# Values 0 and 1 and the gates ahead of k's transpose in every pass; rotations on VectorE, squares on ScalarE

## The edit

In passes 1 to 7 the products of values 0 and 1 and of the gates move ahead of k's transpose on TensorE, and the two copies of values 0 and 1 move ahead of the building of the q heads on ScalarE; the two matmuls of `keep_busy` at that place go. The two adds of the rotations move from GpSimd to VectorE. The squares of raw move from VectorE to ScalarE, which takes them from PSUM ahead of its copy of raw. The product of the gate with raw moves from GpSimd to VectorE and no longer waits for the variance; GpSimd keeps the power and one multiplication.

```diff
--- before.py
+++ after.py
@@ -87,14 +87,13 @@
 
 
 PASS = """
-        raw3 hT gatedT2 q qrot k krot oproj2 gatedT3 oproj3 kT mod vg0 vg1 vg2 vg3 score00
+        raw3 hT gatedT2 q qrot k krot oproj2 gatedT3 oproj3 vg0 vg1 mod kT vg2 vg3 score00
         score01 score02 score03 score10 score11 score12 raw0 score13 state0 rows2 score20 score21
         score22 state1 score23 raw1 score30 score31 score32 score33 gatedT0 state2 raw2
         oproj0 gatedT1 oproj1
         """.split()
 LATE = [f"raw{T - 1}", "rows2"] + [f"{name}{t}" for t in (T - 2, T - 1) for name in ("gatedT", "oproj")]
-FIRST_PASS = " ".join(PASS).replace("kT mod vg0 vg1 vg2", "vg0 vg1 mod kT vg2").split()
-FILLS = [(i - (name in LATE), name) for i in range(B + 1) for name in (PASS if i else FIRST_PASS) if 0 <= i - (name in LATE) < B]
+FILLS = [(i - (name in LATE), name) for i in range(B + 1) for name in PASS if 0 <= i - (name in LATE) < B]
 FILL = {use: k for k, use in enumerate(FILLS)}
 
 
@@ -184,7 +183,7 @@
         raw, raw_sq = sb("raw", [P, 2, NH, VC]), sb("raw_sq", [P, NH, VC])
         sum_sq, head_eps, head_rstd = (sb(n, [P, NH]) for n in ("sum_sq", "head_eps", "head_rstd"))
         head_var = sb("head_var", [P, 2, NH])
-        gate_rstd, gated, gatedT = sb("gate_rstd", [P, 2, NH, HD]), sb("gated", [P, 2, NH, HD]), sb("gatedT", [P, VH, P])
+        gate_raw, gated, gatedT = sb("gate_raw", [P, 2, NH, HD]), sb("gated", [P, 2, NH, HD]), sb("gatedT", [P, VH, P])
         gates_abs, gates_sign, gates = sb("gates_abs", [P, 2, D]), sb("gates_sign", [P, 2, D]), sb("gates", [P, 2, D])
         gate_ffn = sb("gate_ffn", [P, B, D])
         ow_gated, ob_gated = sb("ow_gated", [P, VH, D]), sb("ob_gated", [P, D])
@@ -231,6 +230,7 @@
             sem, ("c_spread", "ln1_step", "rstd1_ready", "n_ready", "qk_ready", "heads_ready"))
         gates_step, gates_ready, ow_ready, ob_step, x_bias_ready = map(
             sem, ("gates_step", "gates_ready", "ow_ready", "ob_step", "x_bias_ready"))
+        squares_ready, products_ready = sem("squares_ready"), sem("products_ready")
         out_full, outT_ready, norm_step, head_var_ready, pool_norm_step, gated_ready, state_ready = map(
             sem, ("out_full", "outT_ready", "norm_step", "head_var_ready", "pool_norm_step", "gated_ready", "state_ready"))
         ln2_step, rstd2_ready, n2_ready, h2T_full, h2T_ready, logits_full, logits_read = map(
@@ -281,7 +281,7 @@
         def back(g):
             return rows_back[g % 2], 16 * TOP * T * (g // 2 + 1)
 
-        LN_STEPS, NORM_STEPS = 5, 2
+        LN_STEPS = 5
         GATED_AT, TAIL_AT, LOGITS_AT, RANK_AT = 5, 8, 8, 11
 
 
@@ -676,18 +676,12 @@
                     keep_busy(i, 4, 1)
                     out_project(b, T - 1)
                 tile_steps(i, 5)
+                values_and_gates(i, 0)
+                values_and_gates(i, 1)
+                gate_products(i)
                 if i == 0:
-                    values_and_gates(i, 0)
-                    values_and_gates(i, 1)
-                    gate_products(i)
                     shift_and_scale(1)
-                    transpose_k(i)
-                else:
-                    keep_busy(i, 5, 2)
-                    transpose_k(i)
-                    gate_products(i)
-                    values_and_gates(i, 0)
-                    values_and_gates(i, 1)
+                transpose_k(i)
                 values_and_gates(i, 2)
                 tile_steps(i, 6)
                 if b is not None:
@@ -810,7 +804,7 @@
             def take_values(i, t):
 
                 if t == 0 and i > 0:
-                    act.wait_ge(gated_ready, i * T)
+                    act.wait_ge(products_ready, i * T)
                 act.wait_ge(turn_full, filled_at(i, f"vg{t}"))
                 ps = bank(i, f"vg{t}")
                 act.copy(v_sb[:, t, :, 0:HD], ps[:, 0:VD].rearrange("p (h e) -> p h e", h=NH))
@@ -843,9 +837,12 @@
                 act.wait_ge(turn_full, filled_at(i, f"raw{t}"))
 
                 if t >= 2 or i > 0:
-                    act.wait_ge(gated_ready, i * T + t - 1)
-                act.copy(raw[:, t % 2], bank(i, f"raw{t}")[:].rearrange("p (h c) -> p h c", h=NH)[:, :, 0:VC])\
-                   .then_inc(read, 1)
+                    act.wait_ge(products_ready, i * T + t - 1)
+                ps = bank(i, f"raw{t}")[:].rearrange("p (h c) -> p h c", h=NH)[:, :, 0:VC]
+                if i * T + t:
+                    act.wait_ge(head_var_ready, i * T + t)
+                act.activation(raw_sq[:], ps, ACT.Square).then_inc(squares_ready, 1)
+                act.copy(raw[:, t % 2], ps).then_inc(read, 1)
 
             def copy_out(i, t):
                 act.wait_ge(out_full, i * T + t + 1)
@@ -926,18 +923,15 @@
                     copy_gated(b, T - 1)
                 tile_steps(i, 4)
                 tile_steps(i, 5)
-                if b is None:
-                    take_values(i, 0)
-                    take_values(i, 1)
+                take_values(i, 0)
+                take_values(i, 1)
                 part_heads(i)
                 copy_k(i)
                 if b is not None:
                     norm2_apply(b)
-                    take_values(i, 0)
                 tile_steps(i, 6)
                 if b is not None:
                     tail_norm_T(b)
-                    take_values(i, 1)
                 take_values(i, 2)
                 take_values(i, 3)
                 tile_steps(i, 7)
@@ -1049,6 +1043,14 @@
                                          scalar=weight("qkb")[:, n:n + 1], in1=table(("cosq", "sinq", "cosk", "sink")[n]),
                                          op0=ALU.add, op1=ALU.mult).then_inc(read, 1)
 
+            def add_rotated(i, n):
+
+                if i > 0:
+                    dve.wait_ge(out_full, i * T)
+                to, a, b, last = ((qT, q_cos, q_sin, "qrot"), (kT, k_cos, k_sin, "krot"))[n]
+                dve.wait_ge(reader(last), read_at(i, last))
+                dve.tensor_tensor(to[:], a[:], b[:], ALU.add).then_inc(qk_ready, 1)
+
             def take_gates(i):
 
                 dve.wait_ge(turn_full, filled_at(i, "mod"))
@@ -1081,16 +1083,19 @@
 
             def head_variance(i, t):
 
-                dve.wait_ge(reader(f"raw{t}"), read_at(i, f"raw{t}"))
-                if t or i > 0:
-                    dve.wait_ge(head_var_ready, i * T + t)
-                dve.tensor_tensor(raw_sq[:], raw[:, t % 2], raw[:, t % 2], ALU.mult).then_inc(norm_step, 1)
-                dve.wait_ge(norm_step, i * (T * NORM_STEPS) + t * NORM_STEPS + 1)
+                dve.wait_ge(squares_ready, i * T + t + 1)
                 dve.tensor_reduce(sum_sq[:], raw_sq[:, :, 0:HD], AX.X, ALU.add)
                 dve.tensor_scalar(head_eps[:], raw_sq[:, :, HD], 1.0, LN_EPS, ALU.max, ALU.mult).then_inc(norm_step, 1)
-                dve.wait_ge(norm_step, i * (T * NORM_STEPS) + t * NORM_STEPS + 2)
+                dve.wait_ge(norm_step, i * T + t + 1)
                 dve.scalar_tensor_tensor(out=head_var[:, t % 2], in0=sum_sq[:], scalar=1.0 / HD, in1=head_eps[:],
                                          op0=ALU.mult, op1=ALU.add).then_inc(head_var_ready, 1)
+
+                dve.wait_ge(reader(f"raw{t}"), read_at(i, f"raw{t}"))
+                dve.wait_ge(reader(f"vg{t}"), read_at(i, f"vg{t}"))
+                if i * T + t >= 2:
+                    dve.wait_ge(gated_ready, i * T + t - 1)
+                dve.tensor_tensor(gate_raw[:, t % 2], silu_g[:, t, :].rearrange("p (h e) -> p h e", h=NH),
+                                  raw[:, t % 2, :, 0:HD], ALU.mult).then_inc(products_ready, 1)
 
             def add_state(i, t):
 
@@ -1311,9 +1316,11 @@
                 rotate(i, "q")
                 tile_steps(i, 2)
                 rotate(i, "qrot")
+                add_rotated(i, 0)
                 tile_steps(i, 3)
                 rotate(i, "k")
                 rotate(i, "krot")
+                add_rotated(i, 1)
                 if b is not None:
                     residual(b, T - 2)
                 tile_steps(i, 4)
@@ -1427,15 +1434,6 @@
 
         @block.gpsimd
         def _(pool):
-            def add_rotated(i, n):
-
-                if i > 0:
-                    pool.wait_ge(out_full, i * T)
-                to, a, b, names = ((qT, q_cos, q_sin, ("q", "qrot")), (kT, k_cos, k_sin, ("k", "krot")))[n]
-                for name in names:
-                    pool.wait_ge(reader(name), read_at(i, name))
-                pool.tensor_tensor(to[:], a[:], b[:], ALU.add).then_inc(qk_ready, 1)
-
             def gate_output(i):
 
                 if i == 0:
@@ -1463,17 +1461,16 @@
             def gate_tile(i, t):
 
                 pool.wait_ge(head_var_ready, i * T + t + 1)
-                pool.wait_ge(reader(f"vg{t}"), read_at(i, f"vg{t}"))
-                base = 2 * t
+                if i * T + t:
+                    pool.wait_ge(gated_ready, i * T + t)
```

(11 more changed lines are left out.)

## What the kernel has to compute

```python
h = layernorm(x) * (1 + ca) + sa                # sa, ca, ga, sb, cb, gb from silu(c) @ wmod; ga, gb bounded away from 0
qr, kr = rotate(h @ q_w + q_b), rotate((h @ k_w + k_b) * SCALING)   # x * cos + swapped(x) * sin
qk = (qr @ kr.T) * mask                         # causal decay, by head
out = (qk / clip(abs(qk.sum(-1)), 1)) @ (h @ v_w + v_b)
out = (out - out.mean()) / sqrt(out.var() + 1e-5)                   # over the 16 features of each head
x = x + ga * ((silu(h @ g_w + g_b) * out) @ o_w + o_b)
h = layernorm(x) * (1 + cb) + sb                # second norm, then the router
x = x + gb * sum over the row's top 2 experts of weight * (silu(h @ w1.T) * (h @ w3.T)) @ w2.T
```

## Where the time went without the edit

| what | before |
|---|---|
| median of 3 runs | 562.73 us (562.41 to 564.85) |
| the profiled execution's own time, and its span | 561.91 us, 560.1 us |
| granted TensorE clock, mean | 0.98 |
| TensorE busy | 498.6 us (89%) |
| GpSimd busy | 323.5 us (58%) |
| VectorE busy | 313.3 us (56%) |
| ScalarE busy | 251.8 us (45%) |
| chain that ended last, by engine | PE 60%, POOL 15%, issue 8%, DVE 6%, ACT 6%, DMA 3% |

### Its profile

The page is one execution under the profiler, slowest core; times in us unless marked ns, Lnnn a source line. Parts: engine busy times, 40 slices in busy tenths (PEclk is TensorE's granted clock), DMA queues, the critical chain, the costliest instruction groups (busy, mean ns, idle before and its releaser), DMA issues.

```text
span 560.1 us, 11009 instructions
## 1 busy us (share of the span) xinstructions
PE 498.6 (89%) x3395; PEld 315.4 (56%) x3395; DVE 313.3 (56%) x1046; ACT 251.8 (45%) x699; POOL 323.5 (58%) x305
## 2 busy tenths in 40 slices
PE   4999998889998998998989998999899988999930
PEld 2466565545664666565645665566566656666620
DVE  4465587366645875665548745564477533533322
ACT  2403511363446335414563457347633465667620
POOL 3338638823562477788524765625657884772752
PEclk9999999999999999999999999999999998999985
DMA  6380121230002000131110201311031124454331
GB/s 213 90 336 0 41 90 56 55 127 2 1 25 89 25 29 25 51 99 34 36 32 8 71 20 38 96 45 43 0 81 39 35 73 118 109 161 133 96 101 42
DMA packets 42437, 38.75 MB, mean 69 GB/s; under 512 B 3472, under 2 KB 37392, under 8 KB 42128
## 3 DMA queue, kind: packets, MB, share of 16 engines
q1 hardware_dynamic: 38288, 29.64, 17.2%
q0 software_dynamic: 4096, 8.43, 5.2%
HBM read 18.70 MB, written 19.35 MB: 68 GB/s over the span
## 4 chain that ended last, share of the span: by engine, by line
PE 60%; POOL 15%; issue 8%; DVE 6%; ACT 6%; DMA 3%; POOLq 0%; ACTq 0%; DVEq 0%
PE bank L484 11%; PE bank L610 10%; PE bank L636 6%; PE bank L514 4%; POOL head_rstd L1468 4%; POOL rows L1485 4%; PE bank L443 4%; POOL y_back L1505 3%; PE bank L653 3%; PE bank L508 3%; PE bank L628 3%; PE bank L467 3%; PE bank L529 2%; ACT q_heads L807 2%; PE bank L545 2%
## 5 line engine op out<-in xcount | busy, mean ns | idle before, releaser
L1468 POOL TENSOR_TENSOR head_rstd<-head_var,minus_half 128x16 f32<-128x16 f32 x32 | 93.2, 2912 | 119.9 <-DVE head_var L1092 119.8
L1077 DVE TENSOR_TENSOR probs<-bank,tab 128x512 f32<-128x512 f32 x128 | 82.4, 686 | 42.6 <-PE bank L514 22.3
L610 PE MATMUL bank<-w_sb,xT 128*128 x198 | 102.9, 601 | 0.0
L1254 DVE TENSOR_TENSOR act_sb<-silu_h,bank 128x256 f32<-128x256 f32 x99 | 41.3, 418 | 81.4 <-ACT silu_h L894 76.2
L484 PE MATMUL bank<-q_heads,kT 32*128 32x512 f32 x256 | 83.8, 638 | 0.7 <-ACT k_rows L821 0.3
L1505 POOL DMA_INDIRECT y_back<-results,dest x64 | 61.8, 966 | 39.0 <-DMA results<-y_rows 20.3
L1485 POOL DMA_INDIRECT rows<-h_rows,dest x64 | 62.9, 982 | 22.5 <-issue 18.7
L636 PE MATMUL bank<-w_sb,actT 128*128 x396 | 62.7, 281 | 0.7 <-ACT y_rows L908 0.7
L894 ACT ACTIVATE silu_h<-bank 128x256 f32<-128x256 f32 x99 | 38.0, 384 | 51.0 <-PE bank L610 50.9
L628 PEld LDWEIGHTS bank<-tab,act_sb 128*128 128x128 f32 x198 | 26.1, 141 | 59.8 <-issue 41.5
L636 PEld LDWEIGHTS bank<-w_sb,actT 128*128 128x128 f32 x396 | 52.4, 192 | 2.0 <-issue 1.2
(11 more groups left out here) (150 smaller groups left out, 845.0 us busy)
## 6 DMA issues: line engine op xcount, KB each, us to landing
tile_rows<-rows SPq DMA_DIRECT2D x15, 322.5 KB, 3.8
results<-y_rows SPq DMA_DIRECT2D x15, 320.0 KB, 2.6
rows<-y_back SPq DMA_DIRECT2D x3, 1483.5 KB, 6.2
x_sb<-in_x SPq DMA_DIRECT2D x8, 256.0 KB
w_sb<-in_w SPq DMA_DIRECT2D x1, 2048.0 KB, 11.8
rows<-y_back SPq DMA_DIRECT2D x2, 967.5 KB, 6.2
out<-x SPq DMA_DIRECT2D x7, 256.0 KB, 2.7
tile_rows<-rows SPq DMA_DIRECT2D x6, 258.0 KB, 3.5
```

Of the source, the lines that this page charges most:

```text
L610: pe.matmul(h_bank[k % 2][:], xT[:, k % 2, :], w13_sb[:, bass.ds(tile_experts[k % 4], 1), :].rearrange("p o c -> p (o c)"), start=True, st ...
L1077: dve.tensor_tensor(probs[:, g * HG:(g + 1) * HG, :], bank(i, f"score{t}{g}")[:].rearrange("p (h m) -> p h m", h=HG), causal.unsqueeze(1). ...
L1254: dve.tensor_tensor(act_sb[:, k % 2, :], silu_h[:, k % 2, :], h_bank[k % 2][:, I:2 * I], ALU.mult).then_inc(act_ready, 1)
L1468: pool.tensor_tensor(head_rstd[:], head_var[:, t % 2], minus_half[:], ALU.pow).then_inc(pool_norm_step, 1)
```

## Timing with the edit

Run time went up by 3.6%.

| what | before | after |
|---|---|---|
| median time, launches taken together | 563.79 us | 584.98 us |
| ratio to the kernel before, 95% interval | | 1.036 (1.031 to 1.042) |
| the profiled execution's own time, and its span | 561.91 us, 560.1 us | 584.27 us, 582.5 us |
| granted TensorE clock, mean | 0.98 | 0.944 |
| GpSimd busy | 323.5 us | 283.9 us |

The account below looks back on a forecast made before the run. The prediction took ScalarE's fixed order, not TensorE, to bound a pass around the change. Later logits +10.5 us, the square +2 and the shorter gated chain -6.5 summed to +6 us: 568.5 us, between 558 and 576.

Parts of the forecast that it names:

- What bounds the stretch: Around the change in a pass: ScalarE's fixed order binds, not TensorE; second norm, transposes, logits and router's first step end it.
- The logits' delay: Logits, and with them masks and scores, come 1.5 us later in each of 7 passes: +10.5 us.
- has less left to do: TensorE between q heads, k's copy, second norm and logits: less work left gives about 1 us of 2.5 us back.
- The other outcome that the prediction named: Expert tiles absorb the logits' delay; shorter gated chain and freer GpSimd give 7 to 8 us: 556 us; faster by over 0.5%: 0.20.
- The square ahead of raw's copy: At a pass's start on ScalarE: delays hT by about 0.4 us, felt by some passes: +2 us.
- The shorter gated chain: From raw to the gated tile: 1.1 us shorter, counting only where TensorE waits for that tile; with the tail's, -6.5 us.
- The sum: Whole kernel: +10.5 + 2 - 6.5 = +6 us, about 568.5 us.
- the forecast range: Whole kernel's time: between 558 and 576 us.

Follow-up runs that it names:

- The moved work alone: Kernel before with rotations' adds and the gate's product on VectorE and squares on ScalarE, order of products as before: 562.52 us against 565.25 us, ratio 0.995.

## Review

### Why the prediction was wrong

The main cause: ScalarE's new order left TensorE idle for 3.05 us in one piece ahead of the second norm's transposes in each of passes 1 to 7, and at three of these seven gaps the granted clock fell from 1.00 to 0.50 for some 10 to 20 us. With 12 unread matmuls put into that gap and nothing else changed, the kernel took 568.06 us (1.005 times the kernel before) at a clock of 0.979; without them it took 584.98 us (1.036 times) at 0.944. So 3.1 of the 3.6 points of loss went with the falls of the clock, and the step that failed is the prediction's sum, "+10.5 + 2 - 6.5 = +6 us": it has no term for the clock.

- What bounds the stretch. The prediction said that ScalarE's fixed order ends it, through the second norm and the logits. That held: with the q heads put back ahead of the two copies of values, the kernel took 563.37 us, 0.996 times the kernel before, although TensorE kept its new order.
- The logits' delay, put at 1.5 us a pass: the second norm 2.5 us later, of which 1 us comes back because TensorE "has less left to do" on the way to the logits. In the changed kernel with the gap filled the second norm began 2.0 to 2.7 us later in a pass, 2.5 us in the mean, as forecast. But only 0.7 us came back in five passes and 0.2 us in passes 1 and 4, so the logits came 1.8 to 2.3 us later, 13.9 us in all for the 10.5 us forecast. That TensorE has less left to do means that it stands idle, and the prediction priced this as waiting alone.
- What the delay costs. With the new order alone and the gap filled the kernel took 573.52 us against 564.69 us, 8.8 us, near the 10.5 us forecast. Without the filling the order alone took 587.63 us against 565.25 us. The other outcome that the prediction named, that the work behind the logits absorbs their delay, came true for a small part: with the order alone and the gap filled, the time from a pass's logits to the next pass was 0.3 to 1.1 us shorter than before in passes 2 to 6.
- The square ahead of raw's copy, put at +2 us. In the changed kernel the time from a pass's first transpose to its first product of q, which waits for hT, grew by 0.13 to 0.17 us a pass, not 0.4: it was 1.0 us in seven passes.
- The shorter gated chain, put at -6.5 us. The moved work alone took 562.52 us against 565.25 us, -2.7 us. The prediction counted all the waits for a gated tile as time to be won; there only the two waits of over 2.5 us gave much, each about 1.4 us. In the new order the moved work may be worth more: with the gap filled, the kernel without it was 8.8 us above the kernel before and the kernel with it 2.8 us. Their clocks differ, 0.970 to 0.975 without it and 0.975 to 0.981 with it, so how much of these 6.0 us is the moved work's stays open.
- The sum, +6 us, which on 562.73 us is 568.7 us (the prediction writes 568.5). The changed kernel with its gap filled took 568.06 us. That is 2.8 us above the median of the kernel before on that chip, and 5.6 us above the 12 of its 25 executions whose clock was 0.977 to 0.980, like that of the filled kernel. Either way it lies inside the forecast range, which was missed by the clock. That it comes so near is in part luck: the logits' delay was put too low, and the square and, as far as the moved work alone shows, the gated chain were put too high.

On the clock: in the kernel after, TensorE was busy for 0.21 us of the three from 120 to 123 us in pass 2, the clock fell in that stretch, and the work behind ran at 0.50 although TensorE was then busy without a break. The Trainium skill, "TensorE: Matmul & The Clock Gate", section "HAM oscillation — how this bites in real kernels", tells of a kernel whose bursts of matmuls wait for DMA: the wait throttles the engine again, so that the next burst starts at half rate, and this returns with every such wait. The trace agrees in passes 2, 3 and 4, and not in passes 1, 5, 6 and 7, which have the same gap of 3.05 us and no fall.

### What to carry to other kernels

When an order is changed, follow each idle stretch of the busiest engine and not their sum alone: here waits of 1.5 us or less became seven of 3.05 us, and what ran behind some of them ran at half the clock. Filling an engine's gap early only helps if what it waits for next comes no later; here the products moved ahead made ScalarE wait for their copies before the work on which all else hung. A kernel that holds unread matmuls to stay busy needs them looked at again whenever its order changes.

### What the runs showed of the hardware

Equal gaps did not have equal effect. In the kernel after the clock fell at the gaps of 3.05 us in passes 2, 3 and 4; with the order alone it fell at those of passes 1, 2, 3 and 6. Passes 5 and 7 had the same gap in both and no fall. What tells them apart was not tried. Nor did every fall come at the same point. In pass 2 of the kernel after it came inside the gap; in pass 4, whose gap ended at 243.15, it came over 1 us later, with TensorE busy again (columns as in the stretches above):

```profile
121.00:121.50 0.50, 0.00 (x0) 0.00 (x0) 0.00 (x0) 0.50 (x3) 0.42 (x2) 1.00 0.00 0
122.00:122.50 0.50, 0.00 (x0) 0.00 (x0) 0.00 (x0) 0.50 (x2) 0.50 (x1) 0.50 0.00 0
...
243.50:244.00 0.50, 0.50 (x4) 0.33 (x3) 0.00 (x0) 0.16 (x1) 0.50 (x1) 1.00 0.00 0
244.50:245.00 0.50, 0.50 (x3) 0.33 (x2) 0.00 (x0) 0.50 (x3) 0.50 (x1) 0.50 0.91 276
```

The clock also fell without such a gap. In the kernel before it stood at 0.50 from 464 to 466 us, behind a wait of 2.53 us for a DMA. In the kernel after it stood at 0.50 from 102 to 104 us, behind a wait of 1.18 us for a gated tile.

Being busy did not bring the clock back at once: in pass 4 it stayed at 0.50 from 245 to 263 us while the records show TensorE busy for all 18 us. The falls of passes 2 and 3 lasted some 10 us.

Raising the variance to the power -1/2 on GpSimd took 3027 ns a time in the kernel after, 2912 ns before, on the same 128x16 elements, so GpSimd was relieved of a little less than the work moved. The adds of the rotations took 0.69 us on VectorE and 1.27 us on GpSimd (medians).
